# Issuing each q tile's four transfers apart and from ScalarE, with one table and the identity taken behind the first row chunk

## What was changed

The four transfers of a q tile, which SyncE issued one behind the other in one beat, are issued by ScalarE, one in each of four beats: 1, 2 or 4 beats apart for the first three chunks, which begin 0, 6 and 16 beats after the last store of their block, and 5 beats apart for the others. The waits (the block's stores, and for chunks from the third on the scores that last read the buffer) stand ahead of the first of the four. At the start, ScalarE issues the transfer of the first block's table (tab_sb, positions 0 to 511) behind the normalisation of the first row chunk, and VectorE takes the statistics of the first row chunk before it casts the identity.

```diff
-def _q_beat(ch):
+def _q_beats(ch):
     stored = ROT_B[BLOCK_ROT[0 if ch < 5 else (ch - 1) // 4] - 1] + 4
-    return stored + ch if ch < 3 else max(ub(16 * (ch - 3) + 7) + 2, stored)
+    if ch < 3:
+        return [stored + (0, 6, 16)[ch] + (1, 2, 4)[ch] * part for part in range(4)]
+    return [max(ub(16 * (ch - 3) + 7) + 2, stored) + 5 * part for part in range(4)]
 
 
 Q_AT = {}
 for _c in range(17):
-    Q_AT.setdefault(_q_beat(_c), []).append(_c)
+    for _part, _b in enumerate(_q_beats(_c)):
+        Q_AT.setdefault(_b, []).append((_c, _part))
...
@@ SyncE @@
-                def load_q(ch):
-                    b = 0 if ch < 5 else (ch - 1) // 4
-                    for s in range(6):
-                        e.wait_ge(s_eo[s], EO_TOT[BLOCK_ROT[b] - 1][s])
-                    if ch >= 3:
-                        e.wait_ge(s_s, 16 * (ch - 3) + 8)
-                    for h in range(2):
-                        for o in range(2):
-                            p0 = 64 * h + 32 * o
-                            e.dma_start(out=q_sb[ch % 3][p0:p0 + 32].rearrange("f p (j c) t -> f (p j) c t", c=2),
-                                        in_=scr_q[0:8].rearrange("j (c h f) o t -> h o f j c t", c=2, h=2)[
-                                            h, o, :, :, :, 128 * ch:128 * ch + 128]).then_inc(s_q[ch % 3], 16)
...
-                    for ch in Q_AT.get(b, []):
-                        load_q(ch)
...
@@ VectorE @@
+                statistics(0)
                 e.wait_ge(s_iden, 16)
                 e.tensor_copy(ident[:], ident_f[:]).then_inc(s_idb, 1)
-                for s in range(5):
+                for s in range(1, 5):
                     statistics(s)
...
@@ ScalarE @@
+                def load_q(ch, part):
+                    b = 0 if ch < 5 else (ch - 1) // 4
+                    h, o = part // 2, part % 2
+                    p0 = 64 * h + 32 * o
+                    if part == 0:
+                        for s in range(6):
+                            e.wait_ge(s_eo[s], EO_TOT[BLOCK_ROT[b] - 1][s])
+                        if ch >= 3:
+                            e.wait_ge(s_s, 16 * (ch - 3) + 8)
+                    e.dma_start(out=q_sb[ch % 3][p0:p0 + 32].rearrange("f p (j c) t -> f (p j) c t", c=2),
+                                in_=scr_q[0:8].rearrange("j (c h f) o t -> h o f j c t", c=2, h=2)[
+                                    h, o, :, :, :, 128 * ch:128 * ch + 128]).then_inc(s_q[ch % 3], 16)
...
-                e.dma_start(out=tab_sb[:], in_=tab[:, :, 0:512]).then_inc(s_tab, 16)
                 for s in range(4):
                     normalise(s)
+                    if s == 0:
+                        e.dma_start(out=tab_sb[:], in_=tab[:, :, 0:512]).then_inc(s_tab, 16)
                     load_rows(s + 4)
...
                     for q in V_AT.get(b - 1, []):
                         evict_a(q)
+                    for ch, part in Q_AT.get(b, []):
+                        load_q(ch, part)
```

## What the kernel has to compute

```python
def reference(x, Wq1, Wq2, Wk1, Wk2, Wv, Wout, bout, lq1, lk1, lq2, lk2, w_gate, w_up, w_down):
    # x: (2, 16384, 1024) f32; H=16 heads, G=2 kv groups, window W=256, step 128, D=64
    xn = layernorm(x)
    q1, q2 = (xn @ Wq1), (xn @ Wq2)              # 16 heads of 64
    k1, k2, v = xn @ Wk1, xn @ Wk2, xn @ Wv      # 2 heads of 64
    q1, k1 = rope(q1, k1); q2, k2 = rope(q2, k2)
    lam = clip(exp(lq1 @ lk1) - exp(lq2 @ lk2) + 0.8, 0.1, 0.9)
    # windows of 256 positions, every 128
    a = softmax(win(q1) @ win(k1).T / 8) @ win(v) \
        - lam * softmax(win(q2) @ win(k2).T / 8) @ win(v)
    s = a.reshape(...)[:, :L] @ Wout + bout
    gate, up = xn @ (w_gate / 127).T, xn @ (w_up / 127).T      # 3072 wide, int32 weights
    g = silu((silu(gate) * up) @ (w_down / 127).T)
    return x + s * g
```

## Where the time went without the edit

| what | us |
|---|---|
| median of 3 runs (range) | 1485.53 (1456.12 to 1575.07) |
| the profiled execution's own time | 1456.21 |
| its span, slowest core (core 4) | 1454.7 |
| spans of cores 0 to 7 | 1450.4, 1439.0, 1445.5, 1433.9, 1454.7, 1427.5, 1443.7, 1438.2 |
| TensorE busy | 1381.6 (95%) |
| VectorE, ScalarE, GpSimd busy | 937.5, 778.7, 790.5 |
| TensorE busy in the 130 us from 160 to 290, cores 4 and 5 | 111.32, 128.61 |
| q_sb transfers: 68 issues by SyncE | 0.303 / 0.492 / 4.524 each on the queue (min, median, max) |
| their time to landing | 2.6 / 5.5 / 22.1 (min, median, max) |
| first scores | at 132.2 |

### Profiler output for the unedited kernel

The page is one execution under the profiler, slowest core; times in us unless marked ns, Lnnn a source line. Parts: engine busy times, 40 slices in busy tenths (PEclk is TensorE's granted clock), DMA queues, the critical chain, the costliest instruction groups (busy, mean ns, idle before and its releaser), DMA issues.

```text
span 1454.7 us, 27024 instructions; the slowest of 8 cores (1427.5 to 1454.7 us)
## 1 busy us (share of the span) xinstructions
PE 1381.6 (95%) x7284; PEld 619.5 (43%) x7426; DVE 937.5 (64%) x1584; ACT 778.7 (54%) x2441; POOL 790.5 (54%) x1314
## 2 busy tenths in 40 slices
PE   4999879799999999999999999999999999999998
PEld 2554424233444434444444444444444444444443
DVE  4897757477766667777666567676666566766311
ACT  4343456467655565555555565656665566565300
POOL 3675857466666546666466644444566544444411
PEclk9999999899999999999999999999999999999999
DMA  9899699998998799999998843444788443342733
GB/s 232 205 230 164 123 141 135 130 149 140 257 227 222 191 209 178 175 206 168 246 289 202 223 108 93 111 103 115 200 222 238 121 107 102 102 102 63 190 128 121
DMA packets 302070, 242.57 MB, mean 167 GB/s; under 512 B 210145, under 2 KB 262370, under 8 KB 301922
## 3 DMA queue, kind: packets, MB, share of 16 engines
q1 hardware_dynamic: 254592, 186.04, 53.7%
q0 software_dynamic: 42992, 43.26, 22.1%
q10 hardware_dynamic: 4338, 11.54, 2.7%
HBM read 203.76 MB, written 45.68 MB: 171 GB/s over the span
## 4 chain that ended last, share of the span: by engine, by line
PE 75%; DMA 7%; SPq 5%; issue 4%; DVE 4%; ACT 3%; POOL 1%; DVEq 0%; POOLq 0%; ACTq 0%
PE ps L810 37%; PE ps L827 20%; PE ps L841 6%; PE ps L732 5%; PE ps L774 4%; DMA dT<-d_sb 3%; SPq L493 3%; PE ps L793 2%; ACT p_sb L1071 2%; DVE negm L930 2%; SPq L543 1%; DMA xrow<-x_attn 1%; DMA w_pair<-wqk 1%; DMA scr_q<-eo 1%; ACT th L1059 1%
## 5 line engine op out<-in xcount | busy, mean ns | idle before, releaser
L810 PE MATMUL ps<-xn_fm,wgu 128*128 128x512 bf16 x2996 | 677.6, 381 | 27.8 <-DVE h_sb L955 9.6
L1071 ACT ACTIVATE p_sb<-ps,negm 128x256 bf16<-128x256 f32 x1024 | 473.6, 474 | 361.6 <-DVE negm L930 359.0
L652 POOL TENSOR_SCALAR p_sb<-p_sb,rz 128x256 bf16<-128x256 bf16 x512 | 253.4, 495 | 494.6 <-DVE rz L935 494.0
L810 PEld LDWEIGHTS ps<-xn_fm,wgu 128*128 128x128 bf16 x3072 | 292.7, 98 | 392.0 <-issue 58.9
L930 DVE TENSOR_REDUCE negm<-ps 128x4 f32<-128x1024 f32 x256 | 311.7, 1217 | 96.2 <-PE ps L774 96.0
L827 PE MATMUL ps<-h_sb,wd_sb 128*128 128x512 bf16 x1502 | 340.6, 379 | 3.8 <-issue 2.9
L654 POOL TENSOR_SCALAR p_sb<-p_sb,rz,lamt 128x256 bf16<-128x256 bf16 x512 | 288.4, 563 | 0.0
L1059 ACT ACTIVATE th<-ps,zbias 128x512 f32<-128x512 f32 x256 | 176.0, 687 | 196.2 <-PE ps L827 107.4
L948 DVE SCALAR_TENSOR_TENSOR hu<-th,ps 128x512 bf16<-128x512 f32 x192 | 131.5, 685 | 155.2 <-ACT th L1059 153.2
L827 PEld LDWEIGHTS ps<-h_sb,wd_sb 128*128 128x128 bf16 x1536 | 147.5, 98 | 184.1 <-issue 10.6
L1071 ACT ACTIVATION_READ_ACCUMULATOR p_sb<-ps,negm 128x1 f32 x1024 | 209.3, 204 | 0.0
(11 more groups left out here) (63 smaller groups left out, 649.8 us busy)
## 6 DMA issues: line engine op xcount, KB each, us to landing
wd_sb<-scr_wd SPq DMA_DIRECT2D x46, 768.0 KB, 5.8
wgu<-wgu_i POOLq DMA_DIRECT2D x48, 512.0 KB, 8.9
wgu<-scr_gu SPq DMA_DIRECT2D x48, 512.0 KB, 3.6
xt<-x_res SPq DMA_DIRECT2D x64, 256.0 KB, 4.3
out<-xt SPq DMA_DIRECT2D x64, 256.0 KB, 3.6
xrow<-x_ffn SPq DMA_DIRECT2D x24, 512.0 KB, 6.2
scr_gu<-wgu SPq DMA_DIRECT2D x24, 512.0 KB, 7.1
scr_q<-eo SPq DMA_DIRECT2D x36, 256.0 KB, 5.9
```

What stands on the lines that cost most here:

```text
L652: e.tensor_scalar(p_sb[r][:, h, 0, :], p_sb[r][:, h, 0, :], rz[:, r, 2 * h:2 * h + 1], CY, ALU.mult, ALU.mult)
L810: ins = e.matmul(ring_bank(RB[b][0]), wgu[x][:, 8 * up + k, :], xn_fm[:, k, 512 * half:512 * half + 512], start=(k == 0), stop=(k == 7))
L1071: ins = e.activation(p_sb[u % 4][:, h, p, :], score_ps(u)[:, h, p, :], AF.Exp, bias=negm[:, u % 4, i:i + 1], scale=1.0, accum_out=zs[:, u ...
```

## Timing with the edit

New time over old: 0.9895, so faster.

The changed kernel takes 0.9895 of the time of the kernel before, 95% interval 0.9849 to 0.9941. Its four runs took 1439.92, 1443.79, 1449.45 and 1694.39 us (median 1446.62), the four of before 1456.12, 1466.48, 1485.53 and 1575.07 us (median 1476.01).

The account below looks back on a forecast made before the run. TensorE, busy 95% of the span, was taken as the bound. Gains of about 20, 4 and 1 us bring core 4 from 1456 to about 1431 us; 3 us for slow transposes gives 1434 us, range 1418 to 1460.

Parts of the forecast that it names:

- Both stalls on core 4 go, worth about 20 us: TensorE's 6.88 and 8.96 us stands behind late d_sb transposes vanish, with the slower matmuls after them: 15.8 + 4.1 us.
- The opening gives 4 us, since q no longer delays the stores of eo: Before the stalls, most of TensorE's 5.2 us wait for r_e goes as eo's buffers come free sooner: say 4 us.
- The start gives a net 1 us: First row chunk, landing after 15.15 us, comes 1 to 2 us earlier; first rotation may wait for the table.
- ScalarE pays nothing: ACT (ScalarE) issues 68 transfers but is busy 54% of the span with a loose deadline, so nothing is charged.
- the rival: ACT's waits and issue pauses cost TensorE 0.5 to 4 us at each of 17 chunks: about 1475 us; slower 0.07.
- The slowest core ends at 1434 us, between core 4's 1431 and core 5's old time: Core 5, at 1427.5 us, gains only 5; the slowest core ends between, with 3 us for slow transposes: 1434 us.
- 3 us on average: Transposes may still be slow once on some core after the change, costing 3 us on average.

## Looking back

### Why the prediction was right on the stalls and wrong on the size

The main cause of the gain is shown: the groups of four q transfers no longer stand in front of the transposes of d_sb in SyncE's queue. Before, from 160 to 290 us, four q issues held SyncE for 4.8 to 11.8 us, and the transpose right behind them for another 3.9 to 13.3 us (median 9.4); transposes landed up to 26.6 us after their issue began. VectorE waited for its d_sb buffer 10.6 to 25.5 us per core on seven cores, and TensorE ran dry for 4.4 to 9.0 us once or twice on the same cores. After, VectorE waits at most 4.3 us per core, and TensorE's busy time in the 130 us from 160 to 290 us rose from 120.2 to 128.9 us as the mean of the cores. Measured by how much earlier TensorE starts one and the same weight load, the stretch gave 11.3 of the 11.8 us by which the mean span of the profiled executions fell.

**What each half does.** Moving the transfers without spacing them loses: with the four back to back but issued by ScalarE, the waits of VectorE for dT were gone on all but one core, and the kernel still became 1.7% slower than the one before (interval 0.9 to 2.6%). Twelve issues held ScalarE for 24.13 us on one core, and TensorE waited 20.23 us for the rows that ScalarE should have normalised. Spacing them without moving them gains, but less: issued one at a time by SyncE the ratio was 0.9941, against 0.9895 with both, and the median issue of a transpose right behind a q transfer was 7.6 us. The intervals of these two overlap (0.9907 to 0.9976 and 0.9849 to 0.9941). The busy time of the stretch, 122.2 against 128.9 us, and a third kernel, with the transfers on ScalarE one beat apart from the fourth tile on, are firmer signs: its eight runs average 1441.8 us, the eight with the transfers spaced on SyncE 1450.7 us, those of before 1457.0. Bursts issued by GpSimd, whose engine has slack too, were not tried.

The Trainium skill, "DMA: Bandwidth & Descriptors", section "Issuing engines are not separate DMA queues", says that issuing from several engines saves only the sequencer's time for the issue, "which is usually small relative to the DMA itself". The traces agree that the other queue does not make the transfers themselves faster: the transposes from 160 to 290 us landed 13.4 us after their issue began in the median before, and 14.2 us after. They differ on the size of the issue here: spaced, an issue of q takes 0.31 us; back to back in this stretch, four held SyncE for 7.9 us in the median before, where each of them landed 7.5 to 23.4 us after its issue began.

**Both stalls on core 4 go, worth about 20 us: right.** The same weight loads start 21.9 us earlier by the end of that stretch on core 4, with the granted clock back from 0.93 to 1.00 of full speed, that is at the 2.4 GHz level throughout. Its busy time rose by 18.0 us (129.30 less 111.32). Part of the price of a stall is the slower matmuls behind it: 5.51 us for fifteen where sixteen take 3.63. One reading was off without harm: the transpose that took 23.37 us to land was the second behind its group of q transfers, not the first, whose issue alone took 9.84 us.

**The opening gives 4 us, since q no longer delays the stores of eo: the right way on core 4, mis-sized for the kernel: 0.3 us measured.** TensorE's wait for r_e, VectorE's products with sine and cosine, did vanish on every core (2.3 to 7.2 us before), and core 4, which meets no new wait, gained 7.4 us there. As the mean of the cores it was 0.4 us of busy time and 0.3 us by the weight loads. The forecast left out that TensorE would wait for the first q tile in its place, 3.0 to 8.8 us on six of eight cores; one transfer of that tile took 21.58 us to land on the slowest core. With the first three tiles back on SyncE in bursts the r_e wait returned on three cores and a wait for q_sb stayed on four others, and busy time from 110 to 160 us was 44.7 us, against 45.3. What makes the first tile land late is open. It is not ScalarE's queue alone, since with the transfers spaced on SyncE six cores have the wait too (up to 12.6 us), and not the moved table, since with the old start put back six cores have it as well (up to 10.7 us). Delaying the second tile left 6.3 to 8.4 us on three cores. That the stores and q now share the DMA engines at once is likely, but only argued.

**The start gives a net 1 us: right as the mean of the cores.** The first row chunk landed after 12.21 us on the slowest core, where it took 15.15 on the slowest core before, and busy time up to 110 us rose by 1.1 us; with the old start put back it was 0.8 us less.

**ScalarE pays nothing: right from 150 us on, wrong in the opening.** Later issues take 0.31 us. In the opening, where the transfers are one or two beats apart and much else is in flight, the first eight issues took 24.0 us together on core 2, and 17.0 to 28.2 us on the eight cores. It cost TensorE little, at most 2.7 us of waiting for ScalarE's rows, because ScalarE normalises rows between these issues; where twelve issues stood in front of the next row, as in the back-to-back kernel, the same hold cost 20 us. The forecast named the rival, ScalarE losing 0.5 to 4 us at each of 17 tiles so that the kernel takes about 1475 us. The back-to-back kernel came near that time, 1475.5 to 1494.1 us, but not in that way: TensorE's busy time fell by 15.1 us from 110 to 160 us, by 2.0 from 160 to 290 and by 6.8 from 290 to 372 against the kernel before, and by 1.8 us or less in each stretch behind that. So the spacing, to which the forecast gave no term of its own, decides the sign once ScalarE issues.

**The slowest core ends at 1434 us, between core 4's 1431 and core 5's old time: wrong.** This is the step that missed the size: the three runs average 1444.4 us. Both bounds were off. Core 4, with no wait for q_sb at all, fell to 1420.6 us, 34.1 less where 25 were forecast: 21.9 in the stretch of the two stalls, 7.4 in the opening, 3.4 in the start and 1.4 behind 290 us. Core 5, which was to gain 5 us, lost 4.8: 5.7 us went behind 700 us, where TensorE waits 3.0 us for ScalarE's p_sb once, and why is open. The slowest is another core, 1438.3 us in the profiled execution (core 2) and up to 1447.9 us in another (core 1). Core 2 gained 12.8 us from 160 to 290 us, lost 0.5 us from 110 to 160 us, where it waits 5.6 us for the first q tile, and lost 5.6 us again at 368 us, where it waits 3.5 us for dT. That last one the forecast did allow for, with 3 us on average; the wait for the first q tile it did not. It took the worst core's stalls for the kernel's gain, 22 us of 1456 (a ratio of 0.985), where about 13 to 15 us were measured (0.991 to 0.9895). Its sum starts from 1456 us; set beside the median of 1485.53 us, 1434 would be a fall of 3.5%, which no term of the sum supports.

### What to carry to other kernels

Look at the durations of the issues in the queue's own rows, not only at the landing times: an issue can hold its engine for several us while much else is in flight, and for a third of a us later in the same kernel. Put a beat or so between transfers with many small pieces. Moving a burst from one queue to another moves its hold with it, so take it to another engine only once it is spread, and keep transposes on which a short ring of buffers depends out of its way. In a kernel on eight cores, sum a gain over the mean of all cores and expect the slowest one to be whichever meets the next wait; the worst core's own stalls overstate it.

### What the runs showed of the hardware

- The hold: a q transfer of 128 KB in pieces of 256 bytes takes 0.31 us to issue when it stands apart, and with one beat (about 4 us) between them still 0.31 us in the median, though half of those from 160 to 290 us land more than 14 us after their issue. Back to back, three held ScalarE for 9.66 us and twelve for 24.13 us. From 420 us on, four back to back took only 1.8 to 4.3 us on either queue.
- A transpose takes longer to issue when other transfers share its queue: from 160 to 290 us 7.6 us in the median right behind one q transfer and 9.4 us behind four, against 2.1 us with no q transfer on that queue. Even then single ones took up to 8.1 us, so q is not all that can hold one.
- Landing and issue are separate. Transposes still took up to 20.3 us to land after the change (median 14.2 us from 160 to 290 us, 13.4 before), when TensorE hardly waited for them in that stretch (0.3 us on one core); what had to go was the time in the queue ahead of them.
